# A linear-attention block on one core: the keys' squares get a signal of their own, and their sum goes between two halves of the query's convolution

## The edit

The query's convolution is made in two halves of 512 columns, each with its four operations and its silu (steps conv.q.0 and conv.q.1; the count of convolution steps per half of the work goes from 16 to 20, and that of silu from 4 to 5). The keys' squares and the query's squares get a semaphore each. The keys' norm is cut in two on VectorE: norm_k.0 (the sum and the small addition) stands between conv.q.0 and conv.q.1, and norm_k.1 (the product with the root) behind Bc.1; Be.0 moves from ahead of Bc.1 to behind norm_k.1. ScalarE's order is the same but for the two halves of conv.q. A wait on s_ttf ahead of ScalarE's copy of v0 goes, and the output's third copy waits for both Y.0.0 and Y.0.1.

```diff
     "act":
-        "... Bc.0 Ba.1 R.0 R.1 Bb.1 Z.0 conv.q decay P.v0 Ba.2 K.0 K.1 Bb.2 conv.v0 ..."
+        "... Bc.0 Ba.1 R.0 R.1 Bb.1 Z.0 conv.q.0 conv.q.1 decay P.v0 Ba.2 K.0 K.1 Bb.2 conv.v0 ..."
     "dve":
-        "Ba.0 decay conv.k Bc.0 Ba.1 conv.q Be.0 Bc.1 norm_k Ba.2 conv.v0 cols Bc.2 KK.0 ..."
+        "Ba.0 decay conv.k Bc.0 Ba.1 conv.q.0 norm_k.0 conv.q.1 Bc.1 norm_k.1 Be.0 Ba.2 conv.v0 cols Bc.2 KK.0 ..."
...
+CONV = {("k",): (0, 0, SEQ), ("q", 0): (TAPS, 0, BLK), ("q", 1): (2 * TAPS, BLK, SEQ), ("v0",): (3 * TAPS, 0, SEQ),
+        ("v1",): (4 * TAPS, 0, SEQ)}
+NCONV = TAPS * len(CONV)
+RAW_FREE = {"k": -TAPS, "q": 0, "v0": TAPS, "v1": 3 * TAPS}
...
# TensorE
                     elif kind == "S":
-                        pe.wait_ge(s_sqr, h.A(2, 2))
+                        pe.wait_ge(s_sqq, h.A(1, 1))
...
# ScalarE
                     if kind == "P":
                         i = TILES.index(s[1])
                         if i >= 2 or h.later:
-                            act.wait_ge(s_conv, h.A(16, 4 * i - 4))
+                            act.wait_ge(s_conv, h.A(NCONV, RAW_FREE[s[1]]))
...
-                        if i == 2 and h.later:
-                            act.wait_ge(s_ttf, h.A(2, 0))
...
                     elif kind == "conv":
                         i = TILES.index(s[1])
-                        act.wait_ge(s_conv, h.A(16, 4 * i + 4))
+                        base, lo, hi = CONV[s[1:]]
+                        act.wait_ge(s_conv, h.A(NCONV, base + TAPS))
...
-                        nc.scalar.activation(t, t, ACT.Silu).then_inc(s_silu2, 1)
-                        if i == 1:
+                        nc.scalar.activation(t[:, lo:hi], t[:, lo:hi], ACT.Silu).then_inc(s_silu2, 1)
+                        if s[1:] == ("q", 1):
                             if h.later:
                                 act.wait_ge(half_done["pe"], h.before())
-                            act.wait_ge(s_silu2, h.A(4, 2))
-                            nc.scalar.activation(sqr[1], t, ACT.Square).then_inc(s_sqr, 1)
+                            act.wait_ge(s_silu2, h.A(5, 3))
+                            nc.scalar.activation(sqr[1], t, ACT.Square).then_inc(s_sqq, 1)
...
                             nc.scalar.activation(sqr[0], ktok[a][:].rearrange("p c d -> p (c d)"),
-                                                 ACT.Square).then_inc(s_sqr, 1)
+                                                 ACT.Square).then_inc(s_sqk, 1)
...
# VectorE
                     if kind == "conv":
                         i = TILES.index(s[1])
-                        for hf in range(2):
+                        base, lo, hi = CONV[s[1:]]
+                        for hf in range(lo // BLK, hi // BLK):
                             written(h, ("P", s[1], hf))
...
-                        v.tensor_scalar(t, raw[i % 2][:, TAPS - 1:TAPS - 1 + SEQ], w[:, TAPS - 1:TAPS], None,
+                        v.tensor_scalar(t, raw[i % 2][:, TAPS - 1 + lo:TAPS - 1 + hi], w[:, TAPS - 1:TAPS], None,
                                         ALU.mult).then_inc(s_conv, 1)
...
-                            v.scalar_tensor_tensor(t, raw[i % 2][:, k:k + SEQ], w[:, k:k + 1], t, ALU.mult,
+                            v.scalar_tensor_tensor(t, raw[i % 2][:, k + lo:k + hi], w[:, k:k + 1], t, ALU.mult,
                                                    ALU.add).then_inc(s_conv, 1)
...
-                    elif kind == "norm_k":
-                        dve.wait_ge(s_sqr, h.A(2, 2))
+                    elif kind == "norm_k" and s[1] == 0:
+                        dve.wait_ge(s_sqk, h.A(1, 1))
                         v.tensor_reduce(ssk[:], sqr[0].rearrange("p (c d) -> p c d", d=HD), AX_X,
                                         ALU.add).then_inc(s_kn, 1)
                         dve.wait_ge(s_kn, h.A(3, 1))
                         v.tensor_scalar(ssk[:], ssk[:], HD * EPS_RMS, None, ALU.add).then_inc(s_kn, 1)
+                    elif kind == "norm_k":
                         dve.wait_ge(s_kp, h.A(1, 1))
                         v.tensor_tensor(ktok[a][:], ktok[a][:], rk[:].unsqueeze(2).to_broadcast([P, NCH, HD]),
                                         ALU.mult).then_inc(s_kn, 1)
```

More of the change, by code:

```diff
@@ L80 @@
     "act":
[4 rows of a table removed]
[4 rows of a table added]
     "dve":
[3 rows of a table removed]
[3 rows of a table added]
     "pool":
-        "Bc.0 norm_k Bc.1 KK.0 Bc.2 zero.0 I.0 cols KK.1 KK.2 Bc.3 zero.1 Bc.4 I.1 KK.3 X.1.0 Bc.5 Bc.6 X.1.1 "
-        "X.2.0 Bc.7 X.2.1 X.3.0 X.3.1",
+        "Bc.0 norm_k Bc.1 KK.0 Bc.2 zero.0 I.0 cols KK.1 KK.2 Bc.3 zero.1 Bc.4 I.1 KK.3 X.1.0 Bc.5 Bc.6 X.1.1 X.2.0 "
+        "Bc.7 X.2.1 X.3.0 X.3.1",
 }
@@ L127, in steps @@
             first = [s for s in found if s[0] not in ("gates", "decay")]
-            at = first.index(("conv", "q")) + 1
+            at = max(i for i, s in enumerate(first) if s[:2] == ("conv", "q")) + 1
             return first[:at] + [s for s in found if s[0] in ("gates", "decay")] + first[at:]
@@ L486, in build @@
         s_silu2 = sem("silu_done")
-        s_sqr = sem("squares_ready")
+        s_sqk = sem("k_squares_ready")
+        s_sqq = sem("q_squares_ready")
         s_col = sem("col_steps")
@@ L748, in step @@
                         ps, done = fill(h, s)
-                        pe.wait_ge(s_silu2, h.A(4, 1))
+                        pe.wait_ge(s_silu2, h.A(5, 1))
                         for j in range(4):
@@ L756, in step @@
                         ps, done = fill(h, s)
-                        pe.wait_ge(s_silu2, h.A(4, 4))
+                        pe.wait_ge(s_silu2, h.A(5, 5))
                         for j in range(2):
@@ L1026, in step @@
                         if i == 2:
-                            for f in h.latest([("Y", 0, 1)], own=s):
+                            for f in h.latest([("Y", 0, 0), ("Y", 0, 1)], own=s):
                                 act.wait_ge(full[h.bank(f)], h.nth(f))
@@ L1050, in step @@
                         i = TILES.index(s[1])
-                        for hf in range(2):
+                        base, lo, hi = CONV[s[1:]]
+                        for hf in range(lo // BLK, hi // BLK):
                             written(h, ("P", s[1], hf))
                         t = {"k": qk[a][:, 1, :], "q": qk[a][:, 0, :], "v0": vT[:, 0, :], "v1": vT[:, 1, :]}[s[1]]
+                        t = t[:, lo:hi]
                         w = cw[a][:, TILE_COL[s[1]], :]
@@ L1060, in step @@
                             dve.wait_ge(s_ttf, h.A(2, 0))
-                        v.tensor_scalar(t, raw[i % 2][:, TAPS - 1:TAPS - 1 + SEQ], w[:, TAPS - 1:TAPS], None,
+                        v.tensor_scalar(t, raw[i % 2][:, TAPS - 1 + lo:TAPS - 1 + hi], w[:, TAPS - 1:TAPS], None,
                                         ALU.mult).then_inc(s_conv, 1)
                         for j in range(1, TAPS):
-                            dve.wait_ge(s_conv, h.A(16, 4 * i + j))
+                            dve.wait_ge(s_conv, h.A(NCONV, base + j))
                             k = TAPS - 1 - j
-                            v.scalar_tensor_tensor(t, raw[i % 2][:, k:k + SEQ], w[:, k:k + 1], t, ALU.mult,
+                            v.scalar_tensor_tensor(t, raw[i % 2][:, k + lo:k + hi], w[:, k:k + 1], t, ALU.mult,
                                                    ALU.add).then_inc(s_conv, 1)
@@ L1296, in step @@
                         g = s[1]
-                        pool.wait_ge(s_conv, h.A(16, 16))
+                        pool.wait_ge(s_conv, h.A(NCONV, NCONV))
                         waited_alone(pool)
```

## The computation

```python
yc = conv_general_dilated(xc, conv_w[:, None, :], (1,), [(K - 1, 0)], feature_group_count=conv_dim)  # 4 taps
qkv = silu(swapaxes(yc, 1, 2))
...
def _rmsnorm(x, eps=EPS):
    return x * rsqrt(mean(x * x, axis=-1, keepdims=True) + eps)
q = _rmsnorm(q) * inv
k = _rmsnorm(k) * inv
```

## Baseline

| what | value |
|---|---|
| median of 3 runs | 3389.22 us (3382.05 to 3392.86) |
| the profiled execution | 3395.71 us, span 3393.9 us |
| mean granted TensorE clock | 0.929 |
| PE busy | 2832.7 us (83%) |
| DVE busy | 2383.1 us (70%) |
| ACT busy | 1901.8 us (56%) |
| POOL busy | 1227.4 us (36%) |
| DVE L1066 (conv), 128x1024, qk and stash | x192 each, mean 1285 ns |
| ACT L907 (copy of a projection to raw) | x256, mean 594 ns |

### Profiler output for the unedited kernel

The page is one execution under the profiler, slowest core; times in us unless marked ns, Lnnn a source line. Parts: engine busy times, 40 slices in busy tenths (PEclk is TensorE's granted clock), DMA queues, the critical chain, the costliest instruction groups (busy, mean ns, idle before and its releaser), DMA issues. The chain is left out here.

```text
span 3393.9 us, 66800 instructions
## 1 busy us (share of the span) xinstructions
PE 2832.7 (83%) x22030; PEld 1986.1 (59%) x22030; DVE 2383.1 (70%) x5182; ACT 1901.8 (56%) x4545; POOL 1227.4 (36%) x1544
## 2 busy tenths in 40 slices
PE   5588888888888888888888888888888888889999
PEld 4356666666665666666666656666666666654443
DVE  3577777777777777777777777777777777743222
ACT  1366666666665666666666666666666666631110
POOL 0234444344444444444443444444444444410000
PEclk6689999999999999999999999999999999989999
DMA  2221111221112222111211111211111221110000
GB/s 59 64 46 34 45 45 43 47 46 44 39 42 48 47 46 47 42 39 47 46 46 46 34 44 45 46 46 43 40 43 47 47 47 40 46 68 0 7 6 13
DMA packets 462797, 141.83 MB, mean 42 GB/s; under 512 B 360138, under 2 KB 443338, under 8 KB 457701
## 3 DMA queue, kind: packets, MB, share of 16 engines
q1 hardware_dynamic: 462436, 137.37, 17.1%
HBM read 92.48 MB, written 44.83 MB: 40 GB/s over the span
## 5 line engine op out<-in xcount | busy, mean ns | idle before, releaser
L730 PE MATMUL pp<-hT,wq 128*128 128x512 f32 x1024 | 480.4, 608 | 21.8 <-DVE XI L1255 14.6
L1327 POOL TENSOR_SCALAR ff<-oss,rq 128x2 f32<-128x2 f32 x256 | 107.4, 420 | 816.0 <-ACT t L1014 804.3
L1305 POOL TENSOR_TENSOR XI<-raw,XI 128x512 f16<-128x512 f32 x192 | 222.5, 1159 | 321.0 <-ACT XI L970 318.5
L827 PE MATMUL bk<-S,qk 128*128 128x256 f32 x512 | 179.8, 434 | 173.3 <-DVE S L1205 160.5
L730 PEld LDWEIGHTS pp<-hT,wq 128*128 128x128 f32 x1024 | 188.0, 194 | 230.8 <-issue 173.6
L1226 DVE SCALAR_TENSOR_TENSOR on<-o,ff,zs 128x128 f32<-128x128 f32 x512 | 200.1, 436 | 142.5 <-POOL ff L1333 120.2
L907 ACT ACTIVATE raw<-pp 128x512 f32<-128x512 f32 x256 | 148.8, 594 | 269.5 <-PE pp L730 269.1
L761 PE MATMUL pp<-identity,stash 128*128 128x128 f32 x512 | 114.4, 384 | 179.1 <-ACT stash L912 179.1
L859 PE MATMUL pp<-wz,hT 128*128 128x256 f32 x1024 | 252.8, 391 | 0.0
L1066 DVE SCALAR_TENSOR_TENSOR qk<-raw,cw,qk 128x1024 f32<-128x1024 f32 x192 | 246.7, 1285 | 6.8
L1066 DVE SCALAR_TENSOR_TENSOR stash<-raw,cw,stash 128x1024 f32<-128x1024 f32 x192 | 246.7, 1285 | 6.8
(11 more groups left out here) (205 smaller groups left out, 7035.8 us busy)
## 6 DMA issues: line engine op xcount, KB each, us to landing
stash<-gate_rows SPq DMA_DIRECT2D x32, 1024.0 KB, 5.2
n_rows<-stash SPq DMA_DIRECT2D x128, 256.0 KB, 2.2
wq<-in_wqkv SPq DMA_DIRECT2D x32, 512.0 KB, 3.3
wz<-in_wz SPq DMA_DIRECT2D x32, 256.0 KB, 3.6
wo<-in_wo SPq DMA_DIRECT2D x32, 256.0 KB, 4.2
block_inverses<-WH SPq DMA_DIRECT2D x64, 128.0 KB, 1.8
NB<-n_rows SPq DMA_DIRECT2D x32, 128.0 KB, 3.1
Tw<-block_inverses SPq DMA_DIRECT2D x256, 16.0 KB, 2.8
```

The lines of the kernel that those rows point to most:

```text
L730: last = mm(ps[:], wq[a][:, kt, co:co + HD], hT[:, kt, at:at + BLK], start=(kt == 0), stop=(kt == KT - 1))
L827: mm(bk[:, 0:256], qk[b][:, 1, c * CH:(c + 1) * CH], S[:], start=True, stop=True).then_inc(s_afull, 1)
L1305: g_.tensor_tensor(blocks(XI[l - 1], size, 0, 1, 0), XF[g].rearrange("p u (q e) -> p u q e", e=size), blocks(XI[l - 1], size, 0, 0, 0), AL ...
```

## Forecast, written ahead of the run

The vector engine works almost without a gap, fed by the scalar engine; whichever is late at a hand-over sets the half's length. A mean loss of 1.1 us over 32 halves gives 35 us: 3389 + 35 = 3424 us, range 3386 to 3450.

## Measured

The kernel now needs 2.4% more time.

The kernel got slower: 3468.9 us (median of 4 runs, 3463.99 to 3472.98) against 3389.34 us before (now 4 runs as well), a ratio of 1.0235 with a 95% interval of 1.0222 to 1.0249. The profiled execution has a span of 3469.3 us (before 3393.9), and the mean granted TensorE clock went from 0.929 to 0.919.

A forecast was written before the change was run, and what follows sets the result against it.

The forecast's parts named there:

- this row on ScalarE: The scalar engine's silu, squares, table load, decay and value-product copies, run without a gap; the copies end about 1.9 us later.
- its loss of 1.1 us per half: Mean loss per half where the value's convolution waits for the copies; 32 halves give 35 us.
- The wait of the keys' sum for the keys' squares: Ahead of the second half of the query's convolution; the keys' squares, ready at 1096.69, were said to hardly delay that.
- a half like the one read: At the value's convolution: copies about 1.9 us later, 0.6 us of slack used, about 1.3 us lost.
- where ScalarE was late already: Halves with the scalar engine already late, seen in the 0.62 us wait for zs; loss about 0.8 us.
- The slack: Between the copies' end at 1105.20 and the value's convolution's start at 1105.80: 0.6 us, to be used up.
- The estimate of the split: Query's convolution in two halves, four more vector operations per half of the work: about 0.95 us more, gaps included.

## Afterwards

### Why the direction was right and the size too small

**The main cause.** The keys' sum between the halves of the query's convolution makes the second half end late, and with it the second silu and all that stands behind it on ScalarE: the query's squares, the decay, the copies of the value's product, the keys' copies. With the sum moved behind both halves, and nothing else changed, the kernel took 3381.2 us (ratio to the kernel before 0.9993, 0.9981 to 1.0005) instead of 3468.9. So the place of the sum costs about 88 us (82 by the two ratios, as the two kernels were run beside separate runs of the kernel before) and accounts for the whole loss of some 80 us. On average over 30 halves the copies ended 13.75 us after the start of the query's convolution instead of 11.36, the value's convolution started at 13.79 instead of 11.96, and VectorE's wait for the copies grew from 19.9 to 117.5 us. That the row on ScalarE carries the loss is read from these times; the run with the sum moved back shows the cause, not each link between.

**The forecast.** It said slower, 3424 us, by way of this row on ScalarE; measured were 3468.9 us, beyond the range of 3386 to 3450. The mechanism was named, but its loss of 1.1 us per half was too small: a half got 2.55 us longer. Three of its terms failed. By the means below they are worth about 0.5, 0.2 and 0.7 us per half, over 32 halves the 45 us that the forecast fell short.

1. The wait of the keys' sum for the keys' squares was put at nothing (the squares "hardly delay" it). This step failed: VectorE waited 24.3 us in total there, in 28 of the 32 halves. The forecast read one half, where the squares ended 2.66 us after the query's convolution began. TensorE's transposes of the keys ahead of them took 1.04 us in some halves and up to 1.94 us in others, and then the squares ended at 3.4 to 3.8 us (5.0 in the first half of all). With the change this was so in 28 of the 32 halves (18 before), while the first half of the convolution was done at about 2.8 us. Before, it cost less: the sum waited for the query's squares in any case, which ended at 7.08 us on average. So the copies came 2.4 us later on average, not 1.9. What made the transposes slow is the clock: the granted clock over them was 1.00 in each half with 1.04 us and between 0.50 and 0.67 in each half with over 1.5 us, in both kernels. One half of each kind, from the kernel before and from the change, with the clock of the second (stretch and its length, busy us of PE, PEld, DVE, ACT and POOL with counts, granted clock, DMA share, GB/s; PEld is TensorE's loading of weights):

```profile
1093.73 1.04 PE L752 MATMUL pp<-identity,qk 128*128 128x128 f32 x8
```

```profile
1024.02 1.88 PE L759 MATMUL pp<-identity,qk 128*128 128x128 f32 x8
```

```profile
1024.00:1026.00 2.00, 2.00 (x11) 1.98 (x10) 1.93 (x5) 1.44 (x6) 1.56 (x2) 0.51 0.00 0
```

2. The loss was put at 1.3 us in a half like the one read, at 0.8 us where ScalarE was late already, and at 1.1 us in the mean. This failed too. The slack was right (the value's convolution started 0.60 us after the copies before), but the halves with late keys are the ones where the sum waits. In four of 30 halves of the change the keys' squares ended at 2.65 us; there the value's convolution started 13.0 to 13.1 us after the query's, 1.3 us later than the 11.77 of such a half before, as forecast for that kind. In the other 26 it started at 13.6 to 14.1 us, against 11.9 to 12.2 in the late halves before, so these lost more and not less. Over all halves the loss up to there was 1.83 us, not 1.1: 0.5 us from the first step and 0.2 from taking 1.1 as the mean in place of 1.3.

3. Nothing was put down for what comes behind the start of the value's convolution. There the half lost 0.72 us more: 0.38 us up to the first product of keys and queries, 0.34 us spread over the rest. TensorE's second transposes of the keys need a bank that the copies free; that wait came to 58.1 us in total with the change; before, such a wait is not in the list, and those transposes waited 14.8 us in total for the keys themselves. The timeline of TensorE and its clock, 13 us later in the half whose first transposes took 1.88 us (L745 are the query's sums, L752 the second transposes):

```profile
1034.04 1.84 PE L745 MATMUL tx<-ones,N 128*128 128x1 f32 x16
1037.57 1.90 PE L752 MATMUL pp<-identity,ktok 128*128 128x128 f32 x8 [1.69 <-ACT raw L912]
```

```profile
1036.00:1038.00 2.00, 0.43 (x3) 0.44 (x4) 0.04 (x1) 2.00 (x5) 0.00 (x0) 0.92 0.00 0
1038.00:1040.00 2.00, 2.00 (x11) 2.00 (x10) 1.97 (x2) 1.53 (x4) 0.00 (x0) 0.50 0.04 8
```

After 1.69 us of waiting the granted clock was 0.50, the lower of the two levels (1.2 GHz), and the transposes took 1.90 us; at 1.00 they took 1.09 us. The Trainium skill ("TensorE: Matmul & The Clock Gate", section "What's actually happening") has a busy level of 2.4 GHz and an idle one of 1.2 GHz; the granted clock of these windows agrees. The clock did not fall behind every such wait, and another half of the same execution waited as long:

```profile
394.44 1.09 PE L752 MATMUL pp<-identity,ktok 128*128 128x128 f32 x8 [1.69 <-ACT raw L912]
```

This parts the clock from the wait. In the 13 of 30 halves of the change with fast transposes the first product of keys and queries came 5.80 us after the value's convolution began, as in the 21 fast halves before, although TensorE waited 1.7 us in each of them. In the other 17 it came after 6.77 us, against 6.39 in the 9 slow halves before. So the 0.38 us hang on the halves at the lower clock, which became more and slower, and the wait alone moved nothing up to that product. Why the clock fell in some halves and not in others stays open, and so do the 0.34 us spread over the rest of a half.

**What was right.** The estimate of the split: 0.95 us forecast, and with the two halves of the convolution side by side they ended after 5.60 us instead of 4.71, 0.89 us more. The split alone, with the sum in its old place and waiting for both squares, took 3412.7 us, 27 us more than before (ratio 1.0085, 1.0068 to 1.0102). And the signal: without the split, with one convolution and the sum behind it, the kernel took 3367.1 us (ratio 0.9948, 0.9931 to 0.9966). Of that kernel 1.5 us per half were expected on VectorE's own path, and 0.6 us as far as the copies let it; its halves were 0.55 us shorter. So the parts are: own signal and new order 18 us gained, the split on top of them 14 us lost, the sum between the halves 82 to 88 us lost. The two other changed waits, on s_ttf and on Y.0.0, were in each of these kernels and not taken out by themselves; they are part of the 18 us.

**The row is late as a whole.** It was not enough to take one consumer of the row out of it. With the copies moved ahead of the second silu the value's convolution started 3.3 us earlier and the kernel still took 3474.9 us: VectorE's wait for the copies fell by 97.6 us and its wait for the third chunk's state rose by 106.8, because TensorE stood at the query's sums, which need the query's squares, and these ended 1.7 us later than with the change. With the decay between the silus the copies came 1.1 us earlier, the squares 2.2 us later, and the time was 3473.4 us. With the copies ahead and the query's sums later on TensorE, TensorE waited for the keys' copies at the row's end, and the time was 3505.5 us. I had expected 3375 to 3460 us of these three. In all of them the second silu itself started 1.7 to 2.3 us later than with the change, as what was put ahead of it ended later than the silu's input was there. So they show that each gain ahead of the silu was lost behind it; which wait would bind if the silu had kept its time is not shown.

### What to carry to other kernels

Filling an engine's wait with work is paid for by whoever waits for what that work now stands in front of: before moving an operation, find the first output behind it that another engine needs, and follow that engine's row to its end, not only to its first consumer. A hand-over that looks free in one repetition should be read in many: the spread of its time (2.7 to 3.8 us here) becomes a wait as soon as the slack in front of it is taken away, and it is worth a look at the granted clock where the spread comes from. And a cut through a chain of operations has a price that the rows give beforehand, here 0.9 us for four operations.

### Unexpected on the hardware

The same eight transposes of the keys took 1.04 us or up to 1.94 us within one execution, 18 of 32 times over 1.5 us before the change and 28 of 32 times with it. The rise is not put down to the change: in the six other kernels it was 18 to 28 times, and 28 in the fastest of them, with one convolution and the sum behind it. In the half of the change in which they took 1.88 us, the granted clock was 0.72 in the six microseconds around them; in another half of the same execution it was 1.00 and they took 1.04 us. In two of the runs that moved work on ScalarE, a wait of 1.5 or 2.3 us on TensorE was followed by a granted clock of 0.50 and by products that took 3.07 and 3.78 us, against 1.96 us in the kernel before. Yet in 13 of 30 halves of the change a wait of 1.7 us was followed by a clock of 1.00.
